# Both GpSimd column additions of a block in one window, behind a subtraction that moves ahead of the maxima

### What is the reference?

```python
Rf = S / S.sum(axis=1, keepdims=True)        # S = adj + I
Rb = S / S.sum(axis=0)[:, None]              # needs the column sums of S
for s in range(2):                           # two steps
    logits = (Xa @ W1) @ W2 @ (Xa @ W3).T
    A = softmax over the smallest set of each row that holds 0.9 of its mass
    Xf, Xb, Xa = Rf @ Xf, Rb @ Xb, A @ Xa
    Z += Xf @ U1[s] + Xb @ U2[s] + Xa @ U3[s]
```

### Which lines change?

Before, GpSimd adds the second half of block f in the window that opens when VectorE begins to take the logits of block f+1, and the first half of block f+1 in the window that opens behind the masked product of block f. Now both halves of block f+1 are added in the latter window. This window is now opened by the one-column subtraction that stood behind the maxima and has moved ahead of them. The last two sums of the guess become one instruction with two additions.

```diff
@@ guess @@
                 pool.tensor_tensor(spread[:, 0:3], spread[:, 0:3], spread[:, 3:6], ALU.add)
                 pool.drain()
-                pool.tensor_tensor(spread[:, 0:1], spread[:, 0:1], spread[:, 1:2], ALU.add)
-                pool.drain()
-                pool.tensor_tensor(into, spread[:, 0:1], spread[:, 2:3], ALU.add)
+                pool.tensor_scalar(into, spread[:, 0:1], spread[:, 1:2], spread[:, 2:3], ALU.add, ALU.add)
                 last = pool.drain()
@@ first_step @@
                 guess(0, f, odd)
-                add_columns(f, 1, 2 * f + 2)
                 add_columns(f + 1, 0, 2 * f + 3)
+                add_columns(f + 1, 1, 2 * f + 3)
@@ GpSimd's program @@
             add_columns(0, 0, 1)
+            add_columns(0, 1, 1)
             with loop(pool, 0, HALF - 1) as j:
                 first_step(2 * j, 0)
                 first_step(2 * j + 1, 1)
             first_step(T - 2, 0)
             guess(0, T - 1, 1)
-            add_columns(T - 1, 1, 2 * T)
@@ find_threshold, VectorE @@
                 v.scalar_tensor_tensor(win, e[:, :], level[:, odd:odd + 1], e[:, :], ALU.is_le, ALU.mult, accum_out=col["gl"])
+                v.drain()
                 if s == 0:
-                    v.drain().then_inc(one_stream, 1)
+                    v.tensor_tensor(ex[:, 0:1], means[:, odd, 0:1], col["gl"], ALU.subtract).then_inc(one_stream, 1)
                 else:
-                    v.drain()
+                    v.tensor_tensor(ex[:, 0:1], means[:, odd, 0:1], col["gl"], ALU.subtract)
                 for g in range(nseg):
                     v.max(cand[:, 8 * g:8 * g + 8], win[:, g * segw:(g + 1) * segw])
-                v.tensor_tensor(ex[:, 0:1], means[:, odd, 0:1], col["gl"], ALU.subtract)
                 v.drain()
```

### What does the profiler show before the change?

One profiled execution on the slowest core, in us unless ns is written; L12 is line 12 of the kernel. 1 busy time (PEld: TensorE's weight loads), 2 busy tenths in 40 slices (PEclk: granted clock), 3 DMA queues, 4 the chain that ended last, 5 costly groups with the idle time before them and its releaser, 6 DMA issues.

```text
span 3182.5 us, 60869 instructions
## 1 busy us (share of the span) xinstructions
PE 2672.8 (84%) x19762; PEld 1946.3 (61%) x19762; DVE 2423.4 (76%) x5879; ACT 1878.5 (59%) x1867; POOL 559.5 (18%) x1211
## 2 busy tenths in 40 slices
PE   4488888788886469988898988889599998999899
PEld 2266666565665135555555555555388887888788
DVE  5688888888886678888888888887767776776555
ACT  4677777777873667777777778774322222333333
POOL 0333333323330122212222221221000000000000
PEclk9799999999987779999999999999799999999999
DMA  4223223223232012322222222224333333545565
GB/s 158 86 90 122 101 89 121 101 100 110 101 111 90 7 37 62 80 69 79 74 72 64 77 79 68 79 70 124 118 119 118 119 118 128 163 164 167 177 216 165
DMA packets 205125, 333.57 MB, mean 105 GB/s; under 512 B 93680, under 2 KB 151792, under 8 KB 205040
## 3 DMA queue, kind: packets, MB, share of 16 engines
q1 hardware_dynamic: 205040, 332.51, 32.6%
HBM read 240.84 MB, written 60.95 MB: 95 GB/s over the span
## 4 chain that ended last, share of the span: by engine, by line
issue 36%; PE 30%; DVE 17%; POOLq 8%; DVEq 4%; ACT 2%; POOL 1%; ACTq 1%; DMA 0%; SPq 0%
PE acc L1625 4%; PE acc L1627 4%; PE acc L1626 4%; PE acc_z L1625 3%; PE acc_z L1626 3%; PE acc_z L1627 3%; DVE cand L1078 3%; DVE pb L1072 2%; DVE late L1072 2%; DVE a_l L858 1%; DVEq L1164 1%; POOLq L554 1%; PE acc_p L1630 1%; PE acc_p L1631 1%; PE acc L1630 1%
## 5 line engine op out<-in xcount | busy, mean ns | idle before, releaser
L1625 PE MATMUL acc<-m0h,a_h 128*128 128x257 f16 (+1 forms) x1352 | 377.4, 279 | 34.6 <-issue 28.4
L1577 PE MATMUL acc_p<-m0h,pt 128*128 128x257 f16 x1352 | 379.3, 281 | 0.5 <-ACTq L688 0.5
L1627 PE MATMUL acc<-m0h,a_l 128*128 128x257 f16 (+1 forms) x1352 | 376.6, 279 | 0.0
L1579 PE MATMUL acc_p<-m0h,pt 128*128 128x257 f16 x1352 | 376.3, 278 | 0.0
L1626 PE MATMUL acc<-m0l,a_h 128*128 128x256 f16 x1352 | 375.3, 278 | 0.0
L1578 PE MATMUL acc_p<-m0l,pt 128*128 128x256 f16 x1352 | 374.8, 277 | 0.0
L1625 PE MATMUL acc<-wide,a_h 128*128 128x512 f16 (+1 forms) x1014 | 352.7, 348 | 8.2 <-DVE wide L1415 8.2
L1626 PE MATMUL acc<-wide,a_h 128*128 128x512 f16 (+1 forms) x1014 | 352.4, 348 | 0.0
L1627 PE MATMUL acc<-wide,a_l 128*128 128x512 f16 (+1 forms) x1014 | 352.1, 347 | 0.0
L678 ACT ACTIVATE pt<-acc 128x512 f16<-128x512 f32 (+1 forms) x416 | 225.8, 543 | 162.3 <-PE acc L1554 87.1
L730 ACT ACTIVATE dump<-e,minus_one 128x3327 f16<-128x3327 f32 x104 | 318.9, 3066 | 3.0
(11 more groups left out here) (352 smaller groups left out, 7000.4 us busy)
## 6 DMA issues: line engine op xcount, KB each, us to landing
a<-adj_t SPq DMA_DIRECT2D x104, 832.0 KB, 4.6
pt<-adj_t SPq DMA_DIRECT2D x52, 832.0 KB, 4.5
da_h<-a_h SPq DMA_DIRECT2D x52, 416.0 KB, 2.5
da_l<-a_l SPq DMA_DIRECT2D x52, 416.0 KB, 3.6
a_h<-da_h SPq DMA_DIRECT2D x52, 416.0 KB, 3.3
a_l<-da_l SPq DMA_DIRECT2D x52, 416.0 KB, 3.9
a<-adj_n SPq DMA_DIRECT2D x26, 832.0 KB, 4.5
pt<-adj_n SPq DMA_DIRECT2D x26, 832.0 KB, 4.7
```

Source lines behind the costliest of these rows:

```text
L1577: mm(acc_p[:, 0:D + 1], ph, m0h[:, kt, 0:D + 1], start=kt == 0, stop=False)
L1579: last = mm(acc_p[:, 0:D + 1], pl, m0h[:, kt, 0:D + 1], start=False, stop=kt == T - 1)
L1625: mm(acc[:, 0:width], wh, mh, start=(pass_no > 1 and kt == 0), stop=False)
L1627: last = mm(acc[:, 0:width], wl, mh, start=False, stop=final)
```

### What were the times without the change?

| | before |
|---|---|
| time, median of 3 | 3189.11 us (3185.42 to 3189.78) |
| profiled execution | 3185.3 us, span 3182.5 us |
| busy: TensorE (PE) | 2672.8 us, 84% |
| busy: VectorE (DVE) | 2423.4 us, 76% |
| busy: ScalarE (ACT) | 1878.5 us, 59% |
| busy: GpSimd (POOL) | 559.5 us, 18% |
| column additions (line 533), x52 | 196.3 us busy, mean 3775 ns |

### What was predicted before the run?

VectorE was taken to set the first step's pace. Per block 2.35 us won, about 1.1 returned: net 1.25, times 24 blocks 30 us, less 3 for TensorE; 3189 - 27 = 3162 us, range 3142 to 3186.

### Faster or slower?

Change in run time: -0.6%.

| | before | after |
|---|---|---|
| time, median | 3189.11 us | 3169.45 us (3166.6 to 3171.67) |
| ratio | | 0.994 (95% interval 0.9927 to 0.9953) |
| profiled execution | 3185.3 us, span 3182.5 us | 3166.6 us, span 3164.8 us |

The change makes the kernel 0.6% faster, 20 us. The page after: span, busy times, and the group of the column additions, of the same number and kind, now beside other VectorE work.

What follows compares the result with a forecast made beforehand.

Steps and rivals of the forecast that it cites:

- The masked product stood still while GpSimd added: First step's blocks: the product, reading two SBUF tensors, waits for GpSimd's addition; moving that away removes 2.35 us a block.
- A part comes back behind the maxima: First step's blocks, with both additions beside the maxima: some time returns to VectorE, leaving net 1.25 us a block.
- the scan over the sorted values: VectorE's scan after the maxima reads two streams and was expected to stand still for about 1.0 us.
- the moved subtraction: One-column subtraction on VectorE, moved ahead of the maxima: expected to add about 0.1 us.
- the small one-column comparisons behind the maxima: Rival: the second addition holds them too, losing about 3.2 us a block instead of 1.1; 3209 us; slower given 0.11.
- The merged sum: GpSimd's two sums merged: brings the level earlier, but VectorE is not waiting for it.
- TensorE's chain from the weights to the logits: First step: this chain closes in on VectorE, so 3 us were taken off the gain.

### Why was the prediction right, and which terms were mis-sized?

The forecast was 3162 us, 27 us less, from 3142 to 3186; measured are 3169.45 us, 20 us less. Its mechanism held. Two terms were mis-sized, in opposite directions, so that the forecast came out closer than its parts, by luck: what comes back on VectorE was put too high, and what the other engines then hold up far too low.

**The masked product stood still while GpSimd added: shown.** The product reads the row of exponentials as both of its inputs, from SBUF. With the addition moved away it takes 3.685 us in every block, in place of medians of 6.40 and 5.68 us. With the old window put back alone, the kernel took 3182.01 us, the product is at 6.62 and 5.36 us again, and a block at 33.53 us, as before. This is the main cause of the gain: 2.35 us a block of VectorE's time. The Trainium skill ("SBUF — State Buffer", section "SBUF: two separate sides") says that VectorE with two SBUF inputs and GpSimd share a pair of ports as an exclusive lock, which the one that starts first holds for its whole instruction. The trace agrees: the addition had 2.54 us left when a product began, and that product took 2.34 us more. The other order was seen too, in the kernel before with extra matmuls on TensorE: where the product began 0.12 us ahead of an addition, the product took 3.68 us and the addition 7.15 us instead of 3.72.

**A part comes back behind the maxima: shown, and smaller than forecast.** The forecast gave back 1.1 us a block: 1.0 for the scan over the sorted values, which also reads one tensor as both of its inputs, and 0.1 for the moved subtraction. The scan went from 0.269 to 1.003 us (median), 0.73 us, and ended with the second addition; the moved subtraction added nothing (4.65 us from the product to the step behind the maxima, 4.67 before). So VectorE was spared 1.6 us a block and not 1.25; over the whole program it is busy 36.6 us less (2423.4 - 2386.8).

**The rival, that the small one-column comparisons behind the maxima would be held as well and the time would be 3209 us: fallen.** The comparison that began during the second addition took 0.20 us, as before. A small instruction is not safe as such, though: the one-column subtraction, with two inputs in SBUF, took 2.90 us instead of 0.14 where it met an addition in its old place. That happened in one block of the kernel before, and in five when TensorE had the extra matmuls.

**The merged sum brings nothing in the changed kernel: shown.** With the guess's two sums apart again it took 3170.45 us. With the old window but the rest of the change 8.5 us of gain remained; that part is not explained, and the moved subtraction was not tried alone.

**The term that was too small is TensorE's chain from the weights to the logits.** The forecast took 3 us off for it. Of the 36.6 us that VectorE was spared, the span shows only 17.7 (3182.5 - 3164.8), so 19 us were lost; by the profiles a block went from 33.53 to 32.77 us, 0.76 us. Filling the 2.05 us in which TensorE stood idle ahead of the attention with 16 useless matmuls gives nearly all of it back: the changed kernel's span is then 3147.4 us, 17.4 us less, and its time 3144.39 us, 25 us less. With the same filling the kernel before has a span of 3179.7 us and took 3183.16 us. Between these two VectorE's work differs by 31.9 us (2417.6 - 2385.7) and the span by 32.3: where VectorE does not wait for TensorE's logits, what it is spared came through whole.

**Why there.** In 14 of 23 attentions of the changed kernel the time was 9.4 to 10.2 us in place of 8.5, because the first microseconds ran at a granted clock of 0.51, the 1.2 GHz level. The idle time ahead of them is needed for this: with it filled, every attention ran in 8.54 us. It does not decide alone, for the 9 fast attentions had the same idle time ahead of them; what tells the two apart stays open. The kernel before had slow attentions too, 11 of 22, but VectorE, held by the addition, came to the logits no earlier (it waited 0.6 us for them in 700 us, against 13.4 us after); filling the idle time there gave 0.13%. The Trainium skill ("TensorE: Matmul & The Clock Gate", "Part 1: The HAM clock gate") says that the clock has these two levels and is set by how busy TensorE was before; the runs agree, at 0.51 and 1.00. A second limit stands close behind: VectorE also waits 9.4 us for ScalarE's high halves of the adjacency rows after the change (4.6 us with the idle time filled). With the second addition cut short, the scan's 0.73 us turned into waits for TensorE and ScalarE in the profiled execution, although the median of its executions, 3155.71 us, was 14 us below the change's.

### What carries over to other kernels?

When an instruction takes longer in one stage than the same shape in another, look at what GpSimd does at that time: two streams from SBUF on VectorE and an addition on GpSimd do not overlap, so put the addition beside instructions with one stream, and count what at its end is held instead, however small that instruction is. Before crediting the whole of such a gain, follow the other engines' chains through the block at their slower clock: a chain that hides behind the slow engine in the page before may be the next limit, and its slack has to be read from its slow blocks, not from its fast ones.

### What was not expected of the hardware?

A wait of 2.05 us on TensorE was followed by the lower clock in about half of the blocks only (14 of 23), though it looked alike in all of them. Useless matmuls in that wait made the program faster, by 25 us of 3169, and made next to no difference (0.13%) where another engine was the limit. Of VectorE's instructions beside a GpSimd addition, the maxima, the one-column comparison and the replacements ran at full speed; the scan, which like the product reads one tensor as both of its inputs, was held like it, and so was a subtraction of one column (2.90 us instead of 0.14).
